# Folding a DFT into the input projection, moving a bf16 split to GpSimd, reordering a state-space head and unrolling two expert phases

**Profiler page.** The page is one execution under the profiler, slowest core; times in us unless marked ns, Lnnn a source line. Parts: engine busy times, 40 slices in busy tenths (PEclk is TensorE's granted clock), DMA queues, the critical chain, the costliest instruction groups (busy, mean ns, idle before and its releaser), DMA issues. The chain is left out here.

```text
span 2246.6 us, 41141 instructions
## 1 busy us (share of the span) xinstructions
PE 2073.4 (92%) x14740; PEld 1533.2 (68%) x14740; DVE 1737.4 (77%) x3007; ACT 1377.3 (61%) x2687; POOL 1010.2 (45%) x1475
## 2 busy tenths in 40 slices
PE   6999999968999978999999877899999999998978
PEld 4677777746888855777777544678677686775745
DVE  5777777766888857777777654799999999999953
ACT  1677777655777754777777623656757558566423
POOL 3555555506776646555556122243333333333323
PEclk9999999998999988999999988999999999999969
DMA  4656565520000006555555240000000000000000
GB/s 134 148 148 150 146 150 146 141 64 1 2 1 2 2 11 158 152 147 150 146 148 147 51 191 0 0 1 1 1 1 1 1 1 1 0 1 0 1 15 19
DMA packets 147170, 144.76 MB, mean 64 GB/s; under 512 B 13984, under 2 KB 106784, under 8 KB 146208
## 3 DMA queue, kind: packets, MB, share of 16 engines
q1 hardware_dynamic: 127392, 132.78, 21.5%
q10 hardware_dynamic: 19584, 9.44, 2.3%
HBM read 93.94 MB, written 38.80 MB: 59 GB/s over the span
## 5 line engine op out<-in xcount | busy, mean ns | idle before, releaser
L606 DVE TENSOR_REDUCE sb_f_mx<-ps_f_s 128x2 f32<-128x512 f32 x768 | 506.3, 686 | 215.4 <-PE ps_f_s L354 214.3
L530 ACT ACTIVATE sb_f_pt<-ps_f_t 128x1024 f32<-128x1024 f32 x384 | 382.1, 1023 | 114.3 <-issue 56.3
L1957 POOL TENSOR_TENSOR sb_mb_h<-sb_mb_h 128x512 f32<-128x512 f32 x128 | 166.1, 1320 | 491.3 <-DVE sb_mb_h L1817 491.3
L354 PE MATMUL ps_f_s<-sb_f_stack 96*128 96x256 bf16 x1536 | 286.4, 279 | 21.0 <-DMA sb_f_stack<-f_scr 13.0
L1812 DVE TENSOR_TENSOR_SCAN sb_mb_h<-sb_mb_da,sb_mb_h 128x1024 f32<-128x1024 f32 x128 | 291.0, 2313 | 2.1 <-ACT sb_mb_da L1676 2.1
L1525 PE MATMUL ps_mb_f<-sb_mb_fc,sb_mb_cw 128*128 128x256 f32 x1280 | 285.3, 380 | 2.0 <-ACT sb_mb_fc L1690 2.0
L1525 PEld LDWEIGHTS ps_mb_f<-sb_mb_fc,sb_mb_cw 128*128 128x128 f32 x1280 | 240.2, 190 | 37.2 <-ACT sb_mb_fc L1690 4.3
L1676 ACT ACTIVATE sb_mb_da<-sb_mb_dl,sb_mb_an 128x255 f32<-128x255 f32 x512 | 211.4, 495 | 54.9 <-DVE sb_mb_h L1812 39.4
L371 PE MATMUL ps_f_t<-sb_f_stack 128*128 128x256 bf16 x1536 | 233.0, 274 | 5.5 <-ACT sb_f_pt L530 3.3
L354 PEld LDWEIGHTS ps_f_s<-sb_f_stack 96*128 96x128 bf16 x1536 | 140.7, 99 | 108.6 <-issue 42.1
L427 PE MATMUL ps_f_a<-sb_f_pt,sb_f_v 128*32 128x256 f32 x3072 | 187.2, 384 | 1.6 <-ACT sb_f_v L579 1.6
(11 more groups left out here) (248 smaller groups left out, 4214.8 us busy)
## 6 DMA issues: line engine op xcount, KB each, us to landing
f_scr<-sb_f_parts SPq DMA_DIRECT2D x96, 384.0 KB, 2.7
sb_f_stack<-f_scr SPq DMA_DIRECT2D x192, 192.0 KB, 3.1
sb_f_stack<-f_scr SPq DMA_DIRECT2D x192, 128.0 KB, 3.1
sb_f_stack<-f_scr SPq DMA_DIRECT2D x192, 64.0 KB, 3.3
sb_f_stack<-sb_f_mrow ACTq DMA_DIRECT2D x96, 96.0 KB
sb_mb_cw<-in_cw SPq DMA_DIRECT2D x1, 5120.0 KB, 19.2
sb_prep_wn<-in_wn SPq DMA_DIRECT2D x6, 512.0 KB, 7.5
sb_m_w<-in_w SPq DMA_DIRECT2D x6, 256.0 KB, 3.5
```

The costliest lines, as they stand in the source:

```text
L354: last = nc.tensor.matmul(s_bank[j % 2][:, h, :], stack[0:ROWS, a.n % STACKS, 0, g * GROUP + pair * 2 + h, half * P:(half + 1) * P], stack ...
L530: nc.scalar.activation(pt[:, e.two, g, half, :, :], t_bank[i % 2][:, :, :], ACT.Exp).then_inc(s["pt_sb"], 1)
L606: nc.vector.tensor_reduce(mx[:, a.two, half, head:head + 2], s_bank[j % 2][:, :, :], AX.X, ALU.max)\
L1957: nc.gpsimd.tensor_tensor(hb[:, c, 0:2, :], hb[:, c, 0:2, :], hb[:, c, 2:4, :], ALU.add).then_inc(s["half_sb"], 1)
```

**Starting point.**

| what | value |
| --- | --- |
| time, median of 3 runs | 2253.37 us (2249.54 to 2253.8) |
| profiled execution | 2248.35 us, span 2246.6 us |
| busy over the span | PE 92%, DVE 77%, ACT 61%, POOL 45% |
| mean granted TensorE clock | 0.962 of full |
| first expert phase (m3) | about 1302 to 1378 us from the span's start |
| state-space phase | about 1379 to 2161 us; first product for a scan at 1422.38 |
| second expert phase (m5) and store | about 2161 to 2246.6 us |
| one step of the state-space pipeline | 91.95 us: its output is added (L1892) at 1772.33 and, three steps later, at 2048.18 |
| m3, two tiles of the loop | 6.86 us: VectorE's scaling (L1291) starts at 1350.01 and 1356.87 |
| m3, PE's own work for a tile at full clock | about 3.0 us: up 4 x 0.43, turn 0.38, down 8 x 0.107 (spacing of their starts) |
| m3, wait of turn for GpSimd's product | PE's weight loads idle 0.85 and 1.12 us before it |
| PE, 1500 to 2000 us | dft_d (L1513) 192 matmul instructions, 42.4 us; DFT over positions (L1501) 48, 22.1 us; projection for it (L1492) 24, 6.8 us |
| VectorE waits for the output projection (L1892, 1500 to 2000 us) | 8.9 us in 5 steps |
| head of the state-space phase, PE | convolution of sequence 0 forward 1388.89 to 1395.26, backward 1397.56 to 1402.97 |
| m5, end | last add to x at 2240.77, span ends at 2246.6 |

**Computes.**

```python
x = x + 0.5 * ffn0(ln(x)); x = x + attn0(ln(x)); x = x + 0.5 * ffn0(ln(x))
x = x + 0.5 * moe(ln(x))            # phase "m3"
x = x + mamba(ln(x))
x = x + 0.5 * moe(ln(x))            # phase "m5"

def moe(x):                          # 8 experts, hidden 64, the best 2 kept
    scores = softmax(x @ gate_w); scale = keep_top2(scores)
    xs = scale.T[:, :, None] * x[None]
    return sum_e (silu(xs @ w1) * (xs @ w3)) @ w2

def mamba(hs):
    xz = einsum('bld,ed->bel', hs, in_proj_w)            # 2 x 256 channels
    out = branch(xz); out_b = branch(xz[:, :, ::-1])     # other weights
    x, z = split(xz)
    xf = fftn(x, axes=(-2, -1))                          # channels and positions
    xc = silu(conv1d(concat([xf.real, xf.imag]), fft_conv_w, 5 taps) + b)
    x_out = ifftn(complex(*split(xc)), axes=(-2, -1))
    v = abs(x_out * max(silu(z), -1)); out_f = normalise(v)
    return (out + out_b[:, :, ::-1] + out_f) @ out_proj_w.T

def branch(xz):                      # state 16, dt rank 64, 4-tap causal conv
    x, z = split(xz); x = silu(dwconv(x)); dt, B, C = split(x_proj(x))
    delta = softplus(dt_proj(dt) + bias)
    h[l] = exp(delta*A)*h[l-1] + delta*B*x ;  y = C.h + D*x ;  return y * silu(z)
```

**Modification.** In the state-space phase, the first of the three channel transforms' matrices is multiplied once by the input projection (gw). The Fourier branch then transposes x, transforms positions over 128 channels instead of 256, and dft_d does 8 matmuls instead of 16. The 80 convolution matmuls are cut into nine pieces that begin in slot 1 instead of slot 2. The split of B and C goes from VectorE to GpSimd, ahead of GpSimd's halving in slots 4 and 6. In the head, GpSimd scales the convolution weights, the normalisation runs without interruption, the first backward convolution gets a bank of its own, and the preparation of A moves behind the first softplus.
In the expert phases, loops are written out, GpSimd's copy is gone, gates are found for 4 tiles first and for 12 later, turn lags up by two tiles instead of one, and the statistics are taken tile by tile. The store of the result goes into m5, in four parts.

```diff
 moe_phase
+GATE_A = 4
+TURN_E, DONE_E = 2, 3
...
+                for g in range(TT // 4):
+                    sp.wait_ge(s["x_sb"], 4 * g + 4)
+                    sp.dma_start(d["out"][:, 4 * g:4 * g + 4, :], k.x[:, 4 * g:4 * g + 4, :]).then_inc(s["stored"], 16)
...
             pe.wait_ge(s["loaded"], 16 * len(loads))
...
+            logits(0)
+            for step in steps:
+                f, t = tile(step, 0), tile(step, TURN_E)
+                if t is not None:
+                    turn(t)
+                if f is not None:
+                    up(f)
+                if t is not None:
+                    down(t)
+                if step == 1:
+                    logits(1)
...
-            def fetch(t, p):
-                if later(t, 1):
-                    pool.wait_ge(s["a_ps"], t - 1)
-                nc.gpsimd.tensor_copy(xb[:, p, :], k.xT[:, bass.ds(t * P, P)] if not isinstance(t, int)
-                                      else k.xT[:, t * P:(t + 1) * P]).then_inc(s["xb_sb"], 1)
...
+            gates(0)
+            for step in steps:
+                f, o, z = tile(step, 0), tile(step, DONE_E), tile(step, DONE_E + 1)
+                if o is not None:
+                    finish(o)
+                if f is not None:
+                    scale(f)
+                if z is not None and following:
+                    measure(z)
+                if step == 1:
+                    gates(1)
...
 mamba_phase, TensorE
+PIECES = (0, 10, 19, 28, 37, 46, 54, 62, 71, 80)
...
                     def positions(o):
                         for l in range(2):
-                            last = nc.tensor.matmul(o[:, l * CH_I:(l + 1) * CH_I], xb[:, m.parity, EDGE + l * P:EDGE + (l + 1) * P],
-                                                    win[:, 0:CH_I], start=True, stop=True)
+                            last = nc.tensor.transpose(o[:, l * D:(l + 1) * D], xb[:, m.parity, EDGE + l * P:EDGE + (l + 1) * P],
+                                                       k.ident[:, :])
...
-                                for mat, half in mats:
-                                    for c in range(DC):
-                                        last = nc.tensor.matmul(o[:, mc * N:(mc + 1) * N], gm[:, c, mat, mc * P:(mc + 1) * P],
-                                                                yk[:, c, half * N:(half + 1) * N], start=n == 0, stop=n == 3)
-                                        n += 1
+                                for n, (mat, half) in enumerate(mats):
+                                    last = nc.tensor.matmul(o[:, mc * N:(mc + 1) * N], gw[:, mat, mc * P:(mc + 1) * P],
+                                                            yk[:, 0, half * N:(half + 1) * N], start=n == 0, stop=n == 1)
...
             pe.wait_ge(w.loaded, LOADS)
-            pe.wait_ge(s["wc_sb"], 1)
-            pe.wait_ge(s["zeroed"], 3)
+            for part in range(2):
+                cols = w.gm[:, :, 0:2, :] if part == 0 else w.gm[:, :, 2:3, :]
+                for c in range(DC):
+                    last = nc.tensor.matmul(f_bank[part][:, 0:(2 - part) * CH_I], winr[:, c, :],
+                                            cols[:, c, :, :].rearrange("p t n -> p (t n)"), start=c == 0, stop=c == DC - 1)
+            last.then_inc(s["gw_ps"], 1)
             mamba_schedule(step)
...
 mamba_phase, VectorE
-                if slot in BC_SLOTS:
...
-                    nc.vector.scalar_tensor_tensor(bcr[:, :], bcf[:, :], 1.0, bc[:, f.parity, r, :], ALU.mult, ALU.subtract)\
-                        .then_inc(s["bcr_sb"], 1)
...
 mamba_phase, GpSimd
+            def parts(f, r):
+
+                n = 2 * f.b + r + 1
+                pool.wait_ge(s["bc1_sb"], n)
+                pool.wait_ge(s["bcf_sb"], n)
+                since(pool, "bc_sb", n - 1)
+                nc.gpsimd.tensor_tensor(bcr[:, :], bcf[:, :], bc[:, f.parity, r, :], ALU.subtract).then_inc(s["bcr_sb"], 1)
+                pool.wait_ge(s["bcr_sb"], n)
+                nc.gpsimd.tensor_copy(bct[64:96, :], bcr[64:96, :]).then_inc(s["bc2_sb"], 1)
+                pool.wait_ge(s["bc2_sb"], n)
+                nc.gpsimd.tensor_copy(bc[32:64, f.parity, r, :], bcr[32:64, :]).then_inc(s["bc3_sb"], 1)
+                pool.wait_ge(s["bc3_sb"], n)
+                nc.gpsimd.tensor_tensor(bc[64:96, f.parity, r, :], bcr[64:96, :], bct[64:96, :], ALU.subtract)\
+                    .then_inc(s["bc_sb"], 1)
+                pool.wait_ge(s["bc_sb"], n)
+
             def step(f, m, o):
                 for un in range(UNITS):
+                    if f and un in BC_SLOTS:
+                        parts(f, BC_SLOTS.index(un))
                     if m:
                         halve(m, un)
...
+            pool.wait_ge(w.loaded, LOADS)
+            for r in range(2):
+                nc.gpsimd.tensor_tensor(wc[:, r, :, :], wc[:, r, :, :],
+                                        win[:, 0:CH_I].rearrange("p (o c) -> p o c", o=1).broadcast_to([P, TAPS, CH_I]), ALU.mult)\
+                    .then_inc(s["wc_sb"], 1)
...
-def store_phase(k):
...
-            sp.dma_start(k.d["out"], k.x[:, :, :]).then_inc(stored, 16)
```

More of the change, by code:

```diff
@@ L1126, in moe_phase, with tile @@
         loads = [(wg, "gate_w"), (w1, "w1"), (w3, "w3"), (w2, "w2")]
[L1128 to L1137, removed]
+        parts = (slice(0, GATE_A), slice(GATE_A, TT))
+        logits_ps = [yp[g][:, 0:TT * EXPERTS].rearrange("p (t e) -> p t e", e=EXPERTS) for g in range(2)]
+        steps = range(TT + DONE_E + 1)
+        def tile(step, lag):
+            return step - lag if 0 <= step - lag < TT else None
         @block.sync
@@ L1146, in _, with logits, up, turn @@
                 sp.dma_start(following.wc[:, :, :, :], d["cvr"].partition_broadcast(P)).then_inc(following.loaded, 16)
+            else:
+                for g in range(TT // 4):
+                    sp.wait_ge(s["x_sb"], 4 * g + 4)
+                    sp.dma_start(d["out"][:, 4 * g:4 * g + 4, :], k.x[:, 4 * g:4 * g + 4, :]).then_inc(s["stored"], 16)
+                sp.wait_ge(s["stored"], 16 * (TT // 4))
         @block.tensor
         def _(pe):
+            def logits(g):
+                for t in range(parts[g].start, parts[g].stop):
+                    pe.wait_ge(front.xT_sb, t // 4 + 1)
+                    last = nc.tensor.matmul(logits_ps[g][:, t, :], k.xT[:, t * P:(t + 1) * P], wg[:, :], start=True, stop=True)
+                last.then_inc(s["lg_ps"], 1)
+            def up(t):
+                if t >= 2:
+                    pe.wait_ge(s["u_sb"], t - 1)
+                else:
+                    pe.wait_ge(front.xT_sb, B // 2)
+                nc.tensor.matmul(a1[t % 2][:, :], k.xT[:, t * P:(t + 1) * P], w1[:, :], start=True, stop=True)
+                nc.tensor.matmul(a3[t % 2][:, :], k.xT[:, t * P:(t + 1) * P], w3[:, :], start=True, stop=True).then_inc(s["a_ps"], 1)
+            def turn(t):
+                pe.wait_ge(s["h_sb"], t + 1)
+                if t >= 2:
+                    pe.wait_ge(s["hT_sb"], t - 1)
+                for c in range(CH):
+                    last = nc.tensor.transpose(tp[t % 2][:, c, :], h[:, t % 2, c * P:(c + 1) * P], k.ident[:, :])
+                last.then_inc(s["tp_ps"], 1)
+            def down(t):
+                pe.wait_ge(s["hT_sb"], t + 1)
+                if t >= 2:
+                    pe.wait_ge(s["x_sb"], t - 1)
+                else:
+                    pe.wait_ge(s["sub_sb"], 2)
+                for c in range(CH):
+                    last = nc.tensor.matmul(yp[t % 2][:, 0:D], hT[:, t % 2, c, :], w2[:, c, :], start=c == 0, stop=c == CH - 1)
+                last.then_inc(s["y_ps"], 1)
             for b in range(B):
@@ L1207, in multiply @@
-            def multiply(t, p):
+            for t in range(TT):
                 pool.wait_ge(s["g_sb"], t + 1)
-                if later(t, 1):
+                if t >= 2:
                     pool.wait_ge(s["tp_ps"], t - 1)
[L1211 to L1226, removed]
+                nc.gpsimd.tensor_tensor(h[:, t % 2, :], u1[:, t % 2, :], u3[:, t % 2, :], ALU.mult).then_inc(s["h_sb"], 1)
         @block.scalar
         def _(act):
+            def exponent(g):
+                act.wait_ge(s["sub_sb"], g + 1)
+                nc.scalar.activation(lg[:, parts[g], :], lg[:, parts[g], :], ACT.Exp).then_inc(s["exp_sb"], 1)
@@ L1242, in _ @@
-            schedule(act, step)
+            exponent(0)
+            for step in steps:
+                f, t = tile(step, 0), tile(step, TURN_E)
+                if t is not None:
+                    act.wait_ge(s["tp_ps"], t + 1)
+                    if t >= 2:
+                        act.wait_ge(s["y_ps"], t - 1)
+                    nc.scalar.activation(hT[:, t % 2, :, :], tp[t % 2][:, :, :], ACT.Copy).then_inc(s["hT_sb"], 1)
+                if f is not None:
+                    act.wait_ge(s["u_sb"], f + 1)
+                    nc.scalar.activation(u1[:, f % 2, :], u1[:, f % 2, :], ACT.Silu).then_inc(s["g_sb"], 1)
```

(143 more changed lines are left out.)

141 lines of the change are left out of this document (42 added, 99 removed).

**Outcome.** Run time went down by 2.7%.

The changed kernel takes 2189.82 us (median of 4 runs, 2189.33 to 2191.28) against 2253.33 us for the kernel before: a ratio of 0.9726, 95% interval 0.9713 to 0.9739, so 63.5 us or 2.7% faster. The account by stage is from those two traces.

The account below looks back on a forecast made before the run. VectorE and TensorE were taken to bound the state-space steps together. Savings of 39 + 7 - 7 + 2 + 2 + 21 = 64 us gave 2189, taken as 2192 us for waits that move, range 2174 to 2212.

Parts of the forecast that it names:

- The bound: Steady state-space steps: VectorE and TensorE both bound the time, 87.8 and 87.0 of 90 us busy at full clock.
- TensorE's loss, 6.5 us a step: State-space step: TensorE loses 3.5 in dft_d, 1.7 in the position DFT, 1.3 in its projection; it does not bind.
- The split, 5.6 us a step: State-space step: moving four operations, run twice, takes 5.3 us off VectorE, about 5.6 with gaps; 39 over seven steps.
- 1 us a step come back: State-space step: GpSimd's new work falls beside the scans, which lose 1 us a step, 7 us back in all.
- The wait for the output projection, about 1 us a step: State-space step: VectorE's 1.8 us wait for the output projection shrinks by about 1, giving 7 us in all.
- The seven steps, 39 us net: Seven state-space steps: 39 us from the split, plus 7 from the shorter wait, minus 7 for slower scans.
- The last step, 2 us: Last state-space step, without a next sequence: keeps 2 us of a shorter wait.
- The head, 2 us: State-space head: saves about 2 us, convolutions running back to back but with the new matrix product in front.
- The expert phases and the store, 21 us: Each expert phase saves 9 us (16 x 0.3, about 4 ahead of tiles); statistics and store 1 and 2.5.
- the sum of 64 us: Whole kernel: 39 + 7 - 7 + 2 + 2 + 21 = 64 us saved, or 2189 us.
- The way to slower, a falling clock: State-space steps: clock 0.85 throughout costs some 4.5 us more a step, time about 2265; slower overall given 0.03.

**Why the prediction was right, and which of its terms were off.**

The time forecast, 2192 us with a range of 2174 to 2212, held: 2189.8. The main cause of the 63.5 us is shown by putting parts back. With the folded Fourier branch and the split of B and C both put back, the kernel took 2217.8 us: so the fold and the move of the split to GpSimd, together, give 28.0 us, and the expert phases with the head's other edits the rest, 35.5 us (32.7 against the kernel before as timed beside that run).

| step of the pipeline (time of the kernel), expert phases new | branch unfolded | branch folded |
| --- | --- | --- |
| split on VectorE | 91.92 us (2217.8) | 92.29 us (2227.9) |
| split on GpSimd | 89.86 us (2208.3) | 86.64 us (2189.8) |

**The bound.** The forecast took VectorE and TensorE as joint bounds of a step, 87.8 and 87.0 of 90 us busy. That is what the four times show: moving the split alone wins 9.6 us, because TensorE then binds with 88.4 of 89.9 us busy and VectorE waits 3.2 us for the output projection; folding alone loses 10.0; both win 28.0. In the pipeline alone, without the head and the unchanged code, the profiles have 13.7 won, 4.6 lost and 31.3 won. The forecast booked the whole gain to VectorE's split and called the fold what keeps TensorE from binding, which fits, but it gave no price to either part alone. "Folded" here is the whole edit: the convolution's pieces and the order of TensorE's work went with it in each run.

**TensorE's loss, 6.5 us a step.** It lost 6.8, but the terms were not those of the sum: the DFT over channels lost 3.5 and the one over positions 1.7, as forecast, while the projection for it lost 0.7 and could not lose the 1.3 of the sum, as all of it took 1.1.

**The split, 5.6 us a step.** The work left VectorE, but its busy time fell by 3.8, from 89.8 to 85.9. The four operations were 5.3 of it, and 1.5 came back in the scans: of eight pairs of scans in a step, three now lie beside GpSimd's split or beside the halving that it delays, and they grew from 4.65, 4.46 and 4.46 us to 5.09, 5.06 and 4.96. The forecast had let 1 us a step come back, for which it gave no row: this term was mis-sized. The Trainium skill, page "GPSIMD Engine Reference", section "Specifications", says that GpSimd's SBUF interfaces are shared with VectorE, with contention for VectorE instructions that have two SBUF inputs. The trace agrees: the scan reads two tensors in SBUF and grows, and the product with B, which reads one from PSUM, keeps its 1.21 us also where GpSimd works beside it.

**The wait for the output projection, about 1 us a step.** VectorE's wait for it fell from 10.7 us in six steps to 5.6: 0.85 a step, close to the forecast.

**The seven steps, 39 us net.** They went from 640.3 to 607.9 us, 32.4 less. Besides the scans, the first two of them won 3.5 and 4.4 where 5.3 is the steady gain, and one step took 88.2 us instead of 86.6 at a granted clock of 0.96.

**The last step, 2 us.** The forecast let the last step, which has no next sequence to project, gain 2 us. It grew by 1.1 in this execution (102.65 to 103.72, from its softplus to the second expert phase), as its wait for the output projection went from 2.86 to 4.08. In the run with a lag of one tile in the expert phases, which has the same state-space phase, it took 102.4 with a wait of 2.72. So the 2 us did not come in either, and the growth is not a steady one.

**The head, 2 us.** It won 3.6. The two convolutions do run back to back. The matrix product put in front of them, 3.63 us long, took part of the gain back: without it the head won 7.7 us with the split on VectorE and 5.4 with it on GpSimd.

**The expert phases and the store, 21 us.** They won 23.3. A tile takes 3.05 us instead of 3.43; with the lag of one tile put back, the rest as changed, the kernel took 11.6 us more, so the lag is the larger part of that, as forecast. Ahead of the tiles 5.6 and 7.1 us were won where the forecast had 4 each: mis-sized, since the wait for the first logits shrank as well. From the first tile's scaling to the last one's, 3.5 and 2.7 us were won where it had 4.8 each, since the gates for the other twelve tiles now stand between the second and the third tile: 7.5 us pass there instead of 6.3 and 6.7. The end of the second phase won 2.4 us (forecast 2.5).

The terms that were too large (6.6 us in the steps, 3.1 in the last one) and those that were too small (1.6 in the head, 2.3 in the expert phases) partly cancel; the sum of 64 us compares with 57.1 between the two profiled executions and 63.5 between the medians. That it came so near the medians is in part luck.

**The way to slower, a falling clock.** The forecast named a clock of 0.85 in all steps as the strongest way to lose. A lower clock appeared, but small: in the changed kernel three steps in five were granted 0.98, 0.96 and 0.98. It appeared plainly with the split back on VectorE and the branch folded, where the steps were granted 0.94: TensorE, relieved of 6.8 us, waited 3.83 us for a transposed tile and 1.92 for VectorE; behind those waits 0.64 and 0.71 of the clock were granted, its busy time was 86.2 us instead of 82.2, and the step became longer than with the work left in. The first of these waits came with the fold: it was at most 0.6 us before the change and is 2.8 us in the changed kernel, where the next sequence's projection (16 matmuls, 3.6 us), which used to run ahead of the DFT over positions, comes behind it. How much of the loss from folding alone is the clock and how much the order was not isolated. By the profiles, 4.3 us of it lie in the head, where the product is, and 4.6 in the pipeline.

**What is left.** Leaving the split out altogether brought the changed kernel only from 2189.8 to 2188.0 us, within the noise, although VectorE had 0.86 us a step less to do: its wait for TensorE grew by 0.5. VectorE was still busy for 85.1 of 86.3 us there, so little is left to win from the split alone.

**What to carry to other kernels.**

Where two engines are each busy for 97% of a step, price a change by both: here relieving VectorE alone won 9.6 us, relieving TensorE alone, with a new order of its work, lost 10.0, and relieving both won 28.0. When work is taken out, look at what the order now hides: with 3.6 us of other matmuls ahead of the DFT over positions, TensorE's wait for ScalarE's copy was 0.6 us; with them behind it, 2.8. Work moved to an idle GpSimd isn't free when it runs beside VectorE operations with two SBUF inputs: it took 5.9 us in place of 2.7, and 1.5 of the 5.3 us a step came back in longer scans. In a chain over three engines, let the consumer lag by two tiles: that alone was worth 11.6 us in two phases of 16 tiles.

**What was not expected of the hardware.**

GpSimd's operations stretch more than the scans beside them: the subtraction of 128x256 took 0.67 us when it started ahead of a scan and 2.67 inside one, a cast of 32x256 0.39 and 2.27, a copy of 128x256 0.40 and 2.39. Three operations so different alone all took about as long as one scan (2.3 to 2.7 us) when they started inside one.

Taking work off TensorE was followed by a lower granted clock: 0.94 in the steps with the branch folded and the split on VectorE, where 1.00 was granted with the branch unfolded, and the step grew from 91.92 to 92.29 us. That the clock alone made it longer was not shown. In the changed kernel every step has a wait of 2.84 or 2.85 us for ScalarE's transposed tile; in three of the five steps between 1570.50 and 2005.76 us matmuls at the lower level follow, and in two they do not (2.85 us before a start at 1584.40, in a step that was granted 1.00). Windows of the kernel after, 2.84 us of idle time ending at 1758.00:

```profile
1744.12:1756.00 11.88, 11.05 (x42) 6.06 (x40) 11.85 (x13) 8.36 (x10) 5.64 (x6) 1.00 0.00 0
1756.00:1760.00 4.00, 2.00 (x3) 0.96 (x4) 4.00 (x4) 3.98 (x10) 2.20 (x2) 0.64 0.00 0
1760.00:1764.00 4.00, 4.00 (x9) 2.52 (x8) 4.00 (x3) 3.35 (x4) 0.00 (x0) 0.50 0.00 0
1764.00:1768.00 4.00, 4.00 (x22) 3.42 (x22) 4.00 (x4) 1.56 (x3) 1.42 (x2) 1.00 0.00 0
```

A granted clock of 0.50 is the level of 1.2 GHz, 1.00 that of 2.4. The Trainium skill, page "TensorE: Matmul & The Clock Gate", section "What's actually happening", says that the throttled state is the default and that activity releases it; these windows agree: 0.50 is granted in the window behind the wait and 1.00 in the next, with TensorE at work in both.
